# Second edge stage: three groups of row buffers instead of two, two items per DVE pass, and indices fetched for three groups at once

## The edit

- `R` gets a third group of buffers (`DEEP = 3`), so the gathers of group b wait for the collection of group b - 3.
- POOL copies the indices of three groups at once, ahead of the last group of the previous three.
- The passes of DVE for product, score and weighting go over two items (four chunks) at once, so there are two of each per group instead of four; the gather semaphores and the signals of PE to DVE (`m_k`) and DVE to PE (`m_pr`, `m_V`) go by pairs of items.
- The loops are six groups wide instead of four (`WIDE = 6`); the first six groups and the last four stand outside the hardware loop.
- `dst_t`, the table of local destinations, is BF16 instead of F32.

```diff
+DEEP = 3
+WIDE = 2 * DEEP
+PAIRS = GROUP // 2
...
+def sweep(eng, n, width, body):
+    def run(i, count, static):
+        for u in range(count):
+            if static:
+                body(i, u, left=n - 1 - width * i - u)
+            else:
+                body(i, u)
+
+    run(0, width, True)
+    with eng.Fori(1, n // width) as i:
+        run(i, width, False)
+    run(n // width, n % width, True)
...
-        R = sb("h_R", [P, 2, GROUP, CH, 2 * D])
-        idx = sb("h_idx", [P, UNROLL, COLS], I32)
+        R = sb("h_R", [P, DEEP, GROUP, CH, 2 * D])
+        idx = sb("h_idx", [P, 2, DEEP, COLS], I32)
...
-        prod = sb("h_prod", [P, 3, CH, D])
+        prod = sb("h_prod", [P, PAIRS, 2 * CH, D])
...
-        pK = [ctx.enter_context(nc.psum_tensor(f"h_pK{n}", [P, CH, D], F32)) for n in range(GROUP)]
+        pK = ctx.enter_context(nc.psum_tensor("h_pK", [P, GROUP, CH, D], F32))
...
-        m_g = [[s.sem(f"h_g{u}_{n}") for n in range(GROUP)] for u in (0, 1)]
+        m_g = [[s.sem(f"h_g{r}_{n}") for n in range(PAIRS)] for r in range(DEEP)]
...
-                def gather(i, u):
-                    b = UNROLL * i + u
-                    h = u % 2
-                    g.tensor_copy(idx[:, u, :], s.src_t[:, ds(b * GROUP, GROUP), :]).then_inc(m_idx, 1)
-                    g.wait_ge(m_idx, b + 1)
-                    g.sem_inc(s.passed, 1)
+                def fetch_indices(b, k):
+                    g.tensor_copy(idx[:, k, :, :], s.src_t[:, ds(b * GROUP, DEEP * GROUP), :].rearrange(
+                        "p (r n) c -> p r (n c)", r=DEEP)).then_inc(m_idx, 1)
+
+                def gather(i, u, left=None):
+                    b = number(i, u)
+                    r, k = u % DEEP, u // DEEP
+                    if r == 0:
+                        g.wait_ge(m_idx, 2 * i + k + 1)
+                        g.sem_inc(s.passed, 1)
                     for n in range(COLS):
-                        if n % CH == 0 and not (first(i) and u < 2):
-
-                            g.wait_ge(m_agg, (b - 2) * GROUP + n // CH + 1)
+                        if n % CH == 0 and not (first(i) and u < DEEP):
+
+                            g.wait_ge(m_agg, (b - DEEP) * GROUP + n // CH + 1)
                             g.sem_inc(s.passed, 1)
-                        g.indirect_dma_start(R[:, h, n // CH, n % CH, :], None, s.qv_d[:, :],
-                                             bass.IndirectOffsetOnAxis(ap=idx[:, u, n:n + 1], axis=0)
-                                             ).then_inc(m_g[h][n // CH], 16)
+                        if r == DEEP - 1 and n == 0:
+                            fetch_indices(b + 1, 1 - k)
+                        g.indirect_dma_start(R[:, r, n // CH, n % CH, :], None, s.qv_d[:, :],
+                                             bass.IndirectOffsetOnAxis(ap=idx[:, k, r, n:n + 1], axis=0)
+                                             ).then_inc(m_g[r][n // (2 * CH)], 16)
...
                     for n in range(GROUP):
-                        if not (first(i) and u == 0):
-
-                            pe.wait_ge(m_pr, (b - 1) * GROUP + n + 1)
+                        if n % 2 == 0 and not (first(i) and u == 0):
+
+                            pe.wait_ge(m_pr, (b - 1) * PAIRS + n // 2 + 1)
...
-                    v.wait_ge(m_g[u % 2][n], 16 * CH * uses(i, u))
-                    v.wait_ge(m_k, (UNROLL * i + u) * GROUP + n + 1)
-                    if n >= 3:
-
-                        v.wait_ge(m_pr, (UNROLL * i + u) * GROUP + n)
-                    v.tensor_tensor(prod[:, n % 3, :, :], pK[n][:, :, :], R[:, u % 2, n, :, 0:D], ALU.mult
+                    v.wait_ge(m_g[u % DEEP][n], 32 * CH * rounds(i, u))
+                    v.wait_ge(m_k, number(i, u) * PAIRS + n + 1)
+                    v.tensor_tensor(prod[:, n, :, :], pK[:, 2 * n:2 * n + 2, :, :].rearrange("p n c d -> p (n c) d"),
+                                    R[:, u % DEEP, 2 * n:2 * n + 2, :, 0:D].rearrange("p n c d -> p (n c) d"), ALU.mult
                                     ).then_inc(m_pr, 1)
...
-                    for n in range(GROUP):
-                        rv = R[:, u % 2, n, :, D:].rearrange("p c (h d) -> p c h d", d=HD)
-                        v.tensor_tensor(rv, rv, ex[:, n * CH:(n + 1) * CH, :].unsqueeze(3)
-                                        .to_broadcast([P, CH, HEADS, HD]), ALU.mult).then_inc(m_V, 1)
+                    for n in range(PAIRS):
+                        rv = R[:, u % DEEP, 2 * n:2 * n + 2, :, D:].rearrange("p n c (h d) -> p (n c) h d", d=HD)
+                        v.tensor_tensor(rv, rv, ex[:, n * 2 * CH:(n + 1) * 2 * CH, :].unsqueeze(3)
+                                        .to_broadcast([P, 2 * CH, HEADS, HD]), ALU.mult).then_inc(m_V, 1)
...
-        s.dst_t = sb("dst_t", [P, IPAD, CH])
+        s.dst_t = sb("dst_t", [P, IPAD, CH], BF16)
```

More of the change, by code:

```diff
@@ L56 @@
 ACOLS = D + 1
-assert ITEMS % (RING * GROUP) == 0 and TILES % DEPTH >= 1
+assert ITEMS % (RING * GROUP) == 0 and TILES % DEPTH >= 1 and GROUPS % WIDE >= 2
 def ds(start, size):
@@ L1500, in edges1, with number, rounds @@
         LINKS = 3
+        def number(i, u):
+            return WIDE * i + u
         def uses(i, u):
-            return i * (UNROLL // 2) + u // 2 + 1
+            return i * (WIDE // 2) + u // 2 + 1
+        def rounds(i, u):
+            return i * (WIDE // DEEP) + u // DEEP + 1
         with nc.Block() as block:
@@ L1508, in _, with load @@
             def _(g):
-                def gather(i, u):
-                    b = UNROLL * i + u
-                    h = u % 2
-                    g.tensor_copy(idx[:, u, :], s.src_t[:, ds(b * GROUP, GROUP), :]).then_inc(m_idx, 1)
-                    g.wait_ge(m_idx, b + 1)
-                    g.sem_inc(s.passed, 1)
+                def fetch_indices(b, k):
[7 more added lines that the diff above has]
+                        g.sem_inc(s.passed, 1)
                     for n in range(COLS):
-                        if n % CH == 0 and not (first(i) and u < 2):
-                            g.wait_ge(m_agg, (b - 2) * GROUP + n // CH + 1)
+                        if n % CH == 0 and not (first(i) and u < DEEP):
+                            g.wait_ge(m_agg, (b - DEEP) * GROUP + n // CH + 1)
                             g.sem_inc(s.passed, 1)
-                        g.indirect_dma_start(R[:, h, n // CH, n % CH, :], None, s.qv_d[:, :],
-                                             bass.IndirectOffsetOnAxis(ap=idx[:, u, n:n + 1], axis=0)
-                                             ).then_inc(m_g[h][n // CH], 16)
-                turns(g, GROUPS, UNROLL, gather)
+                        if r == DEEP - 1 and n == 0:
[3 more added lines that the diff above has]
+                                             ).then_inc(m_g[r][n // (2 * CH)], 16)
+                fetch_indices(0, 0)
+                sweep(g, GROUPS, WIDE, gather)
             @block.sync
             def _(sp):
-                def load(i, u):
-                    b = UNROLL * i + u
+                def load(i, u, left=None):
+                    b = number(i, u)
                     if not (first(i) and u < 2):
@@ L1536, in load @@
                     if not (first(i) and u < 2):
-                        sp.wait_ge(m_k, (b - 1) * GROUP)
+                        sp.wait_ge(m_k, (b - 1) * PAIRS)
                     for n in range(GROUP):
                         sp.dma_start(kt[:, u % 2, n, :], s.k_d[ds(tiles[n] * P, P), :]).then_inc(m_kt[u % 2], 16)
-                turns(sp, GROUPS, UNROLL, load)
+                sweep(sp, GROUPS, WIDE, load)
             @block.tensor
@@ L1550, in expand @@
                     for n in range(GROUP):
-                        if not (first(i) and u == 0):
-                            pe.wait_ge(m_pr, (b - 1) * GROUP + n + 1)
+                        if n % 2 == 0 and not (first(i) and u == 0):
+                            pe.wait_ge(m_pr, (b - 1) * PAIRS + n // 2 + 1)
                         for j in range(CH):
-                            last = pe.matmul(pK[n][:, j, :], OHT[:, u % 2, n, j * P:(j + 1) * P], kt[:, u % 2, n, :],
+                            last = pe.matmul(pK[:, n, j, :], OHT[:, u % 2, n, j * P:(j + 1) * P], kt[:, u % 2, n, :],
@@ L1556, in expand @@
                                              start=True, stop=True)
-                        last.then_inc(m_k, 1)
+                        if n % 2:
+                            last.then_inc(m_k, 1)
                 def collect(i, u):
-                    b = UNROLL * i + u
+                    b = number(i, u)
                     for n in range(GROUP):
                         pe.wait_ge(m_oh, b * GROUP + n + 1)
-                        pe.wait_ge(m_V, b * GROUP + n + 1)
-                        if before(i, u, UNROLL):
+                        if n % 2 == 0:
+                            pe.wait_ge(m_V, b * PAIRS + n // 2 + 1)
+                        if before(i, u, WIDE):
@@ L1566, in collect @@
```

(62 more changed lines are left out.)

## What the kernel has to compute

```python
def _L1_gnn_ref(x, src, dst, Wq, bq, Wk, bk, Wv, bv, Wo, bo):
    N, NUM_HEADS, HEAD_DIM = x.shape[0], 8, 32
    q = (x @ Wq.T + bq).reshape(N, NUM_HEADS, HEAD_DIM)
    k = (x @ Wk.T + bk).reshape(N, NUM_HEADS, HEAD_DIM)
    v = (x @ Wv.T + bv).reshape(N, NUM_HEADS, HEAD_DIM)
    score = jnp.einsum('ehd,ehd->eh', q[src], k[dst]) / np.sqrt(HEAD_DIM)
    attn = jax.nn.softmax(score, axis=1)          # over the heads of one edge
    m = v[src] * attn[:, :, None]
    h = jax.ops.segment_sum(m, dst, num_segments=N).reshape(N, 256)
    return h @ Wo.T + bo
```

## The kernel as it stood

| | |
|---|---|
| time, median of 3 runs | 7712.6 us (7709.32 to 7721.08) |
| the profiled execution | 7687.21 us, its span 7685.4 us |
| busy share of the span | PE 75%, PE weight loads 62%, DVE 68%, ACT 45%, POOL 54% |
| DMA traffic | 1211.78 MB, mean 158 GB/s |
| DMA traffic from 5200 to 6200 us, inside the second edge stage | 250.99 MB |
| mean granted TensorE clock | 0.817 |

### One profiled run, no edit

The page is one execution under the profiler, slowest core; times in us unless marked ns, Lnnn a source line. Parts: engine busy times, 40 slices in busy tenths (PEclk is TensorE's granted clock), DMA queues, the critical chain, the costliest instruction groups (busy, mean ns, idle before and its releaser), DMA issues. The chain is left out here.

```text
span 7685.4 us, 140836 instructions
## 1 busy us (share of the span) xinstructions
PE 5783.6 (75%) x27346; PEld 4780.4 (62%) x27347; DVE 5234.8 (68%) x17524; ACT 3493.4 (45%) x9940; POOL 4187.4 (54%) x4984
## 2 busy tenths in 40 slices
PE   4488888888888881599979777777777777766399
PEld 3376666666676661599945555555555555554288
DVE  8766666666666667433356888888888888878722
ACT  1133333333333330233311676777767776764133
POOL 2477777777777772100012666777777776654122
PEclk9777777777777775799989888888888888887599
DMA  2344444444444444211135787888878787765121
GB/s 89 103 119 120 119 120 120 119 120 119 119 120 119 121 119 160 92 53 55 53 125 196 247 250 246 255 253 252 251 249 254 251 252 248 252 209 186 59 65 48
DMA packets 628633, 1211.78 MB, mean 158 GB/s; under 512 B 107668, under 2 KB 334856, under 8 KB 628582
## 3 DMA queue, kind: packets, MB, share of 16 engines
q0 software_dynamic: 244608, 752.35, 33.7%
q1 hardware_dynamic: 285236, 330.36, 13.6%
q10 hardware_dynamic: 98738, 128.50, 4.8%
HBM read 1074.36 MB, written 136.43 MB: 158 GB/s over the span
## 5 line engine op out<-in xcount | busy, mean ns | idle before, releaser
L1520 POOL DMA_INDIRECT h_R<-qv_d,h_idx x1856 | 1810.5, 976 | 797.9 <-issue 462.3
L569 POOL DMA_INDIRECT e_R<-hq_d,e_idx x1856 | 1796.7, 968 | 712.0 <-issue 523.0
L1568 PE MATMUL h_pA<-h_R,h_OH 128*128 128x256 f32 x3712 | 1124.8, 470 | 609.1 <-ACT h_OH L1616 424.7
L1568 PEld LDWEIGHTS h_pA<-h_R,h_OH 128*128 128x128 f32 x3712 | 872.4, 241 | 862.9 <-ACT h_OH L1616 368.2
L635 PE MATMUL e_pA<-e_R,e_W 128*128 128x256 f32 x3712 | 1339.7, 539 | 0.0
L635 PEld LDWEIGHTS e_pA<-e_R,e_W 128*128 128x128 f32 x3712 | 1023.7, 283 | 226.9
L1555 PE MATMUL h_pK<-h_kt,h_OHT 128*128 128x256 f32 x3712 | 874.3, 384 | 119.4 <-DVE h_prod L1647 106.5
L1647 DVE TENSOR_TENSOR h_prod<-h_pK,h_R 128x512 f32<-128x512 f32 x928 | 616.5, 684 | 428.8 <-DMA h_R<-qv_d,h_idx 367.5
L1555 PEld LDWEIGHTS h_pK<-h_kt,h_OHT 128*128 128x128 f32 x3712 | 698.7, 191 | 255.9 <-DVE h_prod L1647 151.1
L673 ACT ACTIVATE e_ab<-e_dab 128x8 f32<-128x8 f32 x232 | 48.4, 209 | 1565.9 <-DVE e_dab L785 1565.9
L1616 ACT ACTIVATE h_OH<-h_OH,h_ssum,h_minus 128x128 f32<-128x128 f32 x1856 | 739.4, 481 | 7.8
(11 more groups left out here) (314 smaller groups left out, 9139.5 us busy)
## 6 DMA issues: line engine op xcount, KB each, us to landing
h_kt<-k_d SPq DMA_DIRECT2D x928, 128.0 KB
e_drow<-drow_d SPq DMA_DIRECT2D x232, 256.0 KB
h_drow<-drow_d SPq DMA_DIRECT2D x232, 256.0 KB, 5.3
e_R<-hq_d,e_idx POOLq DMA_INDIRECT x1856
h_R<-qv_d,h_idx POOLq DMA_INDIRECT x1856, 3.9
x_d<-f_x ACTq DMA_DIRECT2D x98, 256.0 KB, 2.3
gxrow<-x_d SPq DMA_DIRECT2D x98, 256.0 KB, 2.6
qv_d<-p_qvk ACTq DMA_DIRECT2D x98, 256.0 KB, 2.1
```

Of the source, the lines that this page charges most:

```text
L569: g.indirect_dma_start(R[:, u, n // CH, n % CH, 0:D + 1], None, s.hq_d[:, :], bass.IndirectOffsetOnAxis(ap=idx[:, u, n:n + 1], axis=0)).th ...
L1520: g.indirect_dma_start(R[:, h, n // CH, n % CH, :], None, s.qv_d[:, :], bass.IndirectOffsetOnAxis(ap=idx[:, u, n:n + 1], axis=0)).then_inc ...
L1568: last = pe.matmul(pA[:, n, 0:D], OH[:, u % 2, n * CH + j, :], R[:, u % 2, n, j, D:], start=j == 0, stop=j == CH - 1)
```

## Forecast, written ahead of the run

The prediction took POOL's own pace in the second edge stage as the bound: 1.04 us less a group over 232 groups takes 241 us from 7712.6, giving 7472, plus a little for later-landing transfers: 7480 us, range 7390 to 7610.

## Measured

Faster: a run takes 2.5% less time than it did.

| | before | after |
|---|---|---|
| median | 7716.84 us (7709.32 to 7727.52, 4 runs) | 7518.99 us (7516.53 to 7532.37, 4 runs) |
| the profiled execution | 7687.21 us | 7516.53 us |
| ratio | | 0.9748, 95% interval 0.9734 to 0.9762 |
| second edge stage, first to last gather in the trace | 2668.6 us, 11.51 us a group | 2492.5 us, 10.75 us a group |

The kernel is 2.5% faster, 198 us by the medians; the prediction said 7480 us, which is 233 us less than the 7712.6 us it started from. The profiled executions differ by 171 us. The stage is 176 us shorter there, and the rest of the kernel 5 us longer, so the gain lies in the second edge stage alone. The profiled execution of the kernel before was 30 us shorter than its median, so the traces hold 171 of the 198 us.

What follows compares the result with a forecast made beforehand.

Steps and rivals of the forecast that it cites:

- its split of the saving: Second edge stage: a third buffer removes POOL's 1.2 us wait for PE; three-group indices remove most of the 0.26 us copy.
- POOL becomes the bound: Second edge stage: with waits gone POOL's own pace stays; a group falls by 1.04 us, 232 groups by 241 us.
- The pace of POOL: Per group: eight gathers of 0.979 us with 0.313 us issue gaps take 10.34 us; with a third of a copy, say 10.45.
- the forecast's 7472 us: Whole kernel: 7712.6 us less 241 us saved in the second edge stage, before the allowance for later-landing transfers.
- The 8 us that the prediction added for rows that land later: Allowance for transfers landing later on DMA engines going from a share of 0.80 to 0.88; raises 7472 to 7480 us.
- Fewer, longer passes would only add to DVE's slack: DVE, busy 9.5 us of a group, was put at 0.3 to 0.6 us less; a good part of its row wait stays.
- The strongest counter-case: DMA engines at 0.80 already at their limit; four-chunk product adds 0.3 us a group: 7782 us; slower overall given 0.05.
- The milder counter-case: Second edge stage: longer DVE passes stretch POOL's gathers and eat half the gain, about 7600 us; no chance of its own given.

## Afterwards

### Why the prediction was right, and what it missed

**What set the time.** The time fell from 7716.84 to 7518.99 us because POOL, which issues the gathers, no longer stands still between groups. Before, each group of 11.5 us had 0.96 us in which POOL idled beyond its usual gap, and 0.26 us of index copy. After, the idle time beyond the usual 0.31 us gap is 0.00 us and the copy is at 0.21 us, but the eight gathers take 8.17 us instead of 7.81, which gives 0.36 us back. A group takes 10.75 us; 232 groups make the 176 us by which the stage shrank in the trace.

**It takes two parts of the change at once.** With the third group of buffers alone the kernel took 7621.31 us (ratio 0.9888); with the indices for three groups alone 7756.10 us (1.0058); with both, and DVE's passes left as they were, 7419.80 us (0.9625). That is 1.1% gained and 0.6% lost apart, and 3.8% gained together. All three have the six-wide loops and the BF16 table, which were not tried by themselves. The reason is in POOL's rows of the kernel before: behind a copy that it waits for, its next gather comes 0.97 us later, and in 96 of 157 groups PE's release of the buffers came within that gap. Take the wait for PE away and the copy's gap remains (0.73 us a group); take the copy away and POOL waits for PE instead (1.50 us a group beyond its usual gap). The prediction took both away together and built its sum from what POOL then has left, so its total did not suffer from this, but its split of the saving was wrong. It read 1.2 us a group as a wait for PE that the third buffer takes away; with the third buffer alone POOL's waits fell by 0.23 us a group (0.96 to 0.73), since most of what the profile put under PE's name was the gap behind the copy. And it gave the copy 0.26 us and the wait behind it no price. That wait's weight was seen in the changed kernel with the indices copied for each group again: 7716.82 us, the whole gain lost.

**POOL becomes the bound: right.** POOL's longest wait for PE in 1000 us went from 2.4 us to 0.3 us, which is the gap itself. DVE kept its wait for rows (136.3 us before, 136.5 us after in 1000 us), as the prediction said. ACT and PE were not in the way (busy 0.76 and 0.75).

**The pace of POOL: the term that was mis-sized.** The prediction kept the gather of the kernel before, 0.979 us, and came to 10.45 us a group. With the third buffer and the shared indices kept and DVE's passes put back to single items that sum is met: 976 ns a gather and 10.37 us a group. In the kernel as changed the gather is 1.016 us in that stretch and the group 10.75 us. The 0.3 us between, over 232 groups, is 70 us, and with it the forecast's 7472 us would have been about 7540 us. The measured 7519 us lies between. Part of that closeness is luck: by the traces the kernel gained 171 us, by the medians 198. The 8 us that the prediction added for rows that land later stand for nothing in the traces, since POOL never waited for them.

**Fewer, longer passes would only add to DVE's slack: wrong.** The change lets DVE's passes go over two items at once, and the prediction's sum put that at nothing for POOL; it stood in a counter-case alone. DVE did get less to do: busy 0.82 of 11.49 us before, 0.84 of 10.70 us after, so 9.4 and 8.9 us a group. But DVE was not the bound, and the passes over two items hold up POOL, which was. From 5200 to 5800 us, the gathers that ran beside a weighting pass took 1.05 us in the mean and 1.47 at most before, 1.18 us and 2.00 us after; all others took 0.95 us, 0.98 at most, in both kernels. In the timeline of the kernel after:

```profile
6015.97 0.95 POOL L1552 DMA_INDIRECT h_R<-qv_d,h_idx  x1 [0.30 <-issue]
...
6017.06 2.36 DVE L1692 TENSOR_TENSOR h_R<-h_R,h_ex 128x1024 f32<-128x1024 f32 x2
...
6017.22 1.89 POOL L1552 DMA_INDIRECT h_R<-qv_d,h_idx  x1 [0.30 <-issue]
```

That what the pass reads is the cause, and not its length or the fuller DMA engines, was shown by giving the paired weighting an operand in PSUM instead of its second one in SBUF (such a kernel leaves the attention weights out): the pass stayed at 1.20 us, the traffic at 273 GB/s, and the mean gather fell to 0.948 us, with 1.00 us the longest. The length of a pass with two SBUF inputs then sets how long it holds a gather: 1.47 us at most beside the pass of 0.68 us, 2.00 us beside that of 1.20 us. The Trainium skill, GPSIMD Engine Reference, section Specifications, says that the SBUF interfaces of GpSimd are shared with VectorE, with contention from DVE instructions "with two SBUF inputs". The traces agree: the product, which reads one of its inputs from PSUM, and the score, with one input, held up no gather (0.98 us at most). All the paired passes together cost the kernel about 95 us: ratio 0.9748 with them, 0.9625 without. Most of it is the time that gathers took above 0.97 us each, 0.56 us a group against 0.22, or 79 us.

**The DMA engines.** The strongest counter-case was that the DMA engines at a share of 0.80 gave all they could. They did not: 251 GB/s became 270, and 278 with DVE's passes over single items, at a share of 0.86. Rows did land later, 4.7 us after issue in the median where it had been 3.9, and that cost nothing, since the third buffer gives them the time. The milder counter-case, that longer passes stretch POOL's gathers and eat half the gain, is what happened, at a third: 95 of some 290 us.

**What stays open.** With two buffers everything else of the change makes the kernel slower than it was (7894.41 us). There the way from a group's first gather to the release of its first buffer took 23.1 us, before 21.6 us, and DVE and POOL waited for each other; no run tells apart what the product that needs four landed chunks and what the later weighting cost. The indices for three groups with two buffers cost 0.6% and not nothing; the six-wide loops, in that kernel too, were not run alone. And two variants of the passes, both with POOL's waits back, had DVE stop twice in a turn of the loop. Their traces show transfers of instructions at these stops, but not why the code of these two is fetched again in each turn and that of the others is not.

### What to carry to other kernels

When an engine that issues gathers stands still for two reasons in the same place, removing one shows little or nothing: read what the next instruction would have waited for, and judge the removals together. When one engine is the bound, a change that only makes another one more efficient has no gain to give and may cost: here the passes over two items took back a third of what the buffers and the indices had won. Look at the mean time of the bounding engine's own instruction after every change, 979 against 1016 ns here, before looking at waits. And when an engine stands still with nothing to wait for, look at the DMA queues for transfers of instructions.

### What the hardware showed that was not expected

- An indirect DMA issued by POOL took 0.95 us when left alone and up to 2.00 us beside a DVE pass that multiplies two SBUF tensors; the index copy of 8 columns, too, took 0.42 to 0.45 us beside such a pass and 0.20 us elsewhere. Beside the product, with one input in PSUM, no gather took over 0.98 us.
- Behind a copy on POOL that it waits for itself, the next gather came 0.97 us later at the least; the gap between gathers was 0.30 us.
- With the weighting alone put back to single items, and with the weighting reading from PSUM, DVE idled for about 4 us twice in a turn of six groups with nothing to wait for, 124 and 127 us in 1000. From 4250 to 6600 us the queue of instruction transfers moved 185 and 186 packets of 8 KB in these two kernels, and 4 to 8 in the other seven; each of the 68 and 70 stops of over 1 us from 4300 to 6500 us had such a packet in it or at most 0.7 us ahead. The Trainium skill, Runtime: NRT & Kernel Launch, section Instruction fetch mechanics, says that a taken branch whose target lies outside the current two pages of instructions stops the engine for a fetch. The traces agree in so far as the stops come in the same two places of every turn, with instruction packets beside them; no run moved the code to test the branch itself.
